# Three taps of one chunk's causal convolution, moved from VectorE to TensorE with diagonal matrices

## The edit

For the second chunk alone, TensorE adds the three taps to the bank as products with diagonal matrices, one for each block and tap. GpSimd builds the twelve matrices at its start from the identity and the tap weights. They lie in `w_gu`, the buffer of the experts' gate and up weights, so the first loads of those weights wait for the second chunk's convolution. VectorE's steps stay for the other chunks.

```diff
+        def conv_diag(b, tap):
+            return w_gu[:].rearrange("p s n -> p (s n)")[:, bass.ts(b * (TAPS - 1) + tap, P)]
...
+        diag_ready = sem("diag_ready")
...
                     sp.wait_ge(up_ready, m * PAIRS - (SLOTS - j) % SLOTS)
+                else:
+                    sp.wait_ge(conv_ready, 2 * DB)
                 sp.dma_start(w_gu[:, s, :], pair_w[bass.ds(j, 1), :, 0:GU].rearrange("a p n -> (a p) n")) \
                     .then_inc(gu_arrived[s], 16)
...
+            pool.wait_ge(ident_ready, 2)
+            pool.wait_ge(dve_setup, 1)
+            for b in range(DB):
+                for tap in range(TAPS - 1):
+                    nc.gpsimd.tensor_scalar(conv_diag(b, tap), ident[:], w_conv[:, b, tap:tap + 1], None, ALU.mult) \
+                        .then_inc(diag_ready, 1)
             make_dtu(0)
...
-                    if k == conv_slot:
+                    if k == conv_slot and c != 1:
                         dve.wait_ge(tap_ready, c * DB + b + 1)
...
+                    if c == 1 and k == conv_slots(c, b)[2]:
+                        pe.wait_ge(tap_ready, c * DB + b + 1)
+                        pe.wait_ge(diag_ready, DB * (TAPS - 1))
+                        for tap in range(TAPS - 1):
+                            last = mm(piece_bank(first + KH + b)[:], conv_diag(b, tap), u_raw[:, b, tap:tap + T],
+                                      start=False, stop=(tap == TAPS - 2), skip_group_check=True)
+                        last.then_inc(conv_ready, 1)
```

## The computation

```python
proj = jnp.einsum('blh,ph->blp', hidden_states, in_proj_w)
u, gate = jnp.split(proj, 2, axis=-1)
uc = jnp.swapaxes(u, 1, 2)
conv = jax.lax.conv_general_dilated(uc, conv_w, window_strides=(1,), padding=[(K - 1, 0)],
                                    dimension_numbers=('NCH', 'OIH', 'NCH'), feature_group_count=INTER)
u = jax.nn.silu(conv + conv_b[None, :, None])
...
def step(state, xs):
    dt_t, B_t, C_t, u_t = xs
    dA = jnp.exp(dt_t[:, :, None] * A[None])
    state = dA * state + (dt_t * u_t)[:, :, None] * B_t[:, None, :]
    y = jnp.einsum('bdn,bn->bd', state, C_t)
    return (state, y)
```

## The kernel as it stood

| what | value |
|---|---|
| time, median of 3 | 1167.91 us (1165.88 to 1168.69) |
| profiled execution, its own time | 1167.74 us |
| span of the profile | 1165.7 us |
| TensorE busy | 994.7 us, 85% |
| VectorE busy | 933.8 us, 80% |
| ScalarE busy | 399.8 us, 34% |
| GpSimd busy | 639.2 us, 55% |
| all 48 convolution steps of VectorE (L832) | 36.0 us |

### One profiled run, no edit

The page is one execution under the profiler, slowest core; times in us unless marked ns, Lnnn a source line. Parts: engine busy times, 40 slices in busy tenths (PEclk is TensorE's granted clock), DMA queues, the critical chain, the costliest instruction groups (busy, mean ns, idle before and its releaser), DMA issues.

```text
span 1165.7 us, 10797 instructions
## 1 busy us (share of the span) xinstructions
PE 994.7 (85%) x2400; PEld 436.6 (37%) x2400; DVE 933.8 (80%) x1247; ACT 399.8 (34%) x645; POOL 639.2 (55%) x530
## 2 busy tenths in 40 slices
PE   6765677766998997977989987969999999999997
PEld 3422222332433433532433432623333345444443
DVE  4479999989999989789999989699999976333433
ACT  2353446242444652142444642143333322111111
POOL 0056978637867867257877867069888850000000
PEclk9777999888999998997999999989999999999999
DMA  4021112043554452332544542334565532434432
GB/s 150 1 66 54 59 59 70 6 122 113 136 139 136 131 161 71 119 95 98 150 126 127 161 135 90 96 108 141 153 167 149 166 112 69 137 120 135 126 122 68
DMA packets 84496, 129.44 MB, mean 111 GB/s; under 512 B 11740, under 2 KB 32860, under 8 KB 84324
## 3 DMA queue, kind: packets, MB, share of 16 engines
q1 hardware_dynamic: 84144, 128.41, 37.1%
q10 hardware_dynamic: 308, 0.54, 0.2%
HBM read 126.01 MB, written 2.90 MB: 111 GB/s over the span
## 4 chain that ended last, share of the span: by engine, by line
DVE 36%; PE 31%; issue 9%; ACT 2%; DVEq 1%; ACTq 0%
DVE states L896 11%; PE bank L1205 9%; PE bank L1194 8%; DVE d_bu L881 8%; PE bank L1183 7%; DVE bank L913 4%; DVE inter L923 3%; DVE act L904 3%; PE bank L1241 2%; ACT bank L588 1%; PE bank L1154 1%; DVE bank L832 1%; DVE dt L862 1%; PE bank L1178 1%; DVE z_gate L802 1%
## 5 line engine op out<-in xcount | busy, mean ns | idle before, releaser
L470 POOL TENSOR_TENSOR prod<-states,c_repl 128x512 f32<-128x512 f32 x256 | 354.0, 1388 | 215.6 <-DVE states L896 214.6
L896 DVE TENSOR_TENSOR_SCAN states<-bank,carry,d_bu 128x512 f32<-128x512 f32 x248 | 313.3, 1276 | 29.7 <-DVE d_bu L881 14.5
L588 ACT ACTIVATE bank<-dt,a_neg 128x512 f32<-128x512 f32 x256 | 176.2, 690 | 395.1 <-DVE states L896 394.9
L1194 PE MATMUL bank<-h_moe,w_gu 128*128 128x512 f32 x512 | 258.1, 628 | 57.9 <-DVE bank L913 57.7
L1183 PE MATMUL bank<-h_moe,w_gu 128*128 128x512 f32 x512 | 251.2, 614 | 9.8 <-issue 7.5
L479 POOL TENSOR_TENSOR y<-y,prod 128x512 f32<-128x512 f32 x192 | 245.7, 1280 | 17.5 <-ACT y L652 1.5
L1205 PE MATMUL bank<-inter,w_down 128*128 128x512 f32 (+1 forms) x528 | 248.3, 593 | 1.4 <-DVE inter L923 1.4
L1194 PEld LDWEIGHTS bank<-h_moe,w_gu 128*128 128x128 f32 x512 | 95.2, 195 | 203.5 <-DVE bank L913 105.2
L602 ACT ACTIVATE act<-bank 128x512 f32<-128x512 f32 x132 | 77.1, 584 | 229.6 <-PE bank L1183 206.8
L1183 PEld LDWEIGHTS bank<-h_moe,w_gu 128*128 128x128 f32 x512 | 97.6, 198 | 143.4 <-issue 126.6
L913 DVE TENSOR_TENSOR bank<-act,bank 128x512 f32<-128x512 f32 x132 | 91.8, 696 | 70.5 <-PE bank L1194 59.9
(11 more groups left out here) (129 smaller groups left out, 649.5 us busy)
## 6 DMA issues: line engine op xcount, KB each, us to landing
w_gu<-pair_w SPq DMA_DIRECT2D x132, 256.0 KB, 2.7
w_rep<-w_scratch SPq DMA_DIRECT2D x264, 128.0 KB, 3.0
w_down<-pair_w SPq DMA_DIRECT2D x132, 128.0 KB, 2.5
b_rep<-bc_scratch SPq DMA_DIRECT2D x64, 256.0 KB, 4.0
c_repl<-bc_scratch SPq DMA_DIRECT2D x64, 256.0 KB, 4.5
x_tok<-x_in SPq DMA_DIRECT2D x4, 512.0 KB, 3.5
out_dram<-x_mid SPq DMA_DIRECT2D x4, 512.0 KB, 3.1
w_in<-in_proj SPq DMA_DIRECT2D x1, 1024.0 KB, 6.7
```

The source lines that it names most:

```text
L470: nc.gpsimd.tensor_tensor(prod[:, r, e, :], states[:, hf, d, :], c_repl[:, hf, :], ALU.mult).then_inc(prod_done[hf], 1)
L588: nc.scalar.activation(da_bank(p, i, e)[:], dt[p % 2][:, d, :], ACT.Exp, scale=a_neg[:, d, bass.ds(i * HALVES + c // 2, 1)]).then_inc(da_r ...
L896: v.tensor_tensor_scan(states[:, hf, d, :], da_bank(p, i, e)[:], d_input[:, e, :], carry[:, d, bass.ds(i * HALVES + hf, 1)], ALU.mult, ALU ...
L1194: last = mm(up_ps[:], w_gu[:, s, k * 2 * P + P:(k + 1) * 2 * P], h_moe[:, k, :], start=(k == 0), stop=(k == KH - 1))
```

## On the chip

The edit hardly moved the run time (-0.4%).

The changed kernel takes 1162.59 us (median of 6 runs, 1159.20 to 1163.12) against 1166.77 us before (6 runs, 1164.29 to 1168.69): ratio 0.996, 95% interval 0.9943 to 0.9978. The profiled execution took 1159.20 us, with a span of 1157.4 us.

The account below looks back on a forecast made before the run. VectorE was taken to set the pace in the first scan, with GpSimd the next limit. 1167.9 - 9.0 (removed steps) + 1.0 (GpSimd lag) = 1159.9 us, range 1157.0 to 1164.6 us.

Parts of the forecast that it names:

- one term of the sum: First scan: the 1 us charged for GpSimd falling behind before a scan waits for it.
- VectorE sets the pace and 9.0 us leave the path: First scan: VectorE busy 39.67 of 40.00 us; its twelve convolution steps, 749 ns each, all lie on the path.
- TensorE takes the twelve products for some 11 us without delaying anyone: 120 to 166 us: about 0.95 us per product; buffers and decay banks absorb a lag of one or two microseconds.
- the products won the clock back: TensorE, first scan: new products fill idle time before slow sums, so the clock wins some of their 11 us back.
- The feared slow case: TensorE stays at low clock, products cost 21.5 us, ScalarE and scans wait 10.8 us: 1178.7 us; slower given 0.07.
- GpSimd costs 1.0 us, by a lag until a scan waits for it: First scan: GpSimd, 35.0 + 4.7 us of 46, can fall behind about two quarters, then catches up; 1 us charged.
- The diagonals are free, and so is the later load of the weights: Prologue: diagonals built while GpSimd waits, nothing charged; the later weight load waits for a convolution long done.

Follow-up runs that it names:

- the second set: Changed kernel unaltered, measured again beside the follow-up experiments, against the kernel before: 1161.05 us (7 runs) against 1167.17 us (22 runs), ratio 0.9949.

## Afterwards

### Why the prediction was right in direction and range, and where its sum failed

The prediction said 1159.9 us, 8 us less than before, in a range of 1157.0 to 1164.6 us. The kernel took 1162.59 us in the first set of runs and 1161.05 us in the second, 4.2 and 6.1 us less than before. Both 95% intervals of the ratio to before, 0.9943 to 0.9978 and 0.9922 to 0.9976, hold the 5.9 us that the traces show in the first round, where the change acts: from the start of its first `d_bu` (VectorE's product of `dtu` and B that the scans take in) to that of its last one it took 138.1 us before and 132.3 us after. The range held by its width, as one term of the sum was a third of what it came to.

**Main cause.** VectorE lost 8.9 us of convolution steps from a stretch that it sets alone, and got 3.0 us back as longer `d_bu` multiplications. Those with both inputs in SBUF grew from 57.5 to 60.4 us in all. Nearly all of the first round's start beside a GpSimd instruction that reads SBUF, before the change as after it, and end about 1.1 us behind its end; in the convolution's stretch 0.25 to 0.34 us of it was left before, and up to 1.03 us after, and one `d_bu` of 2.31 us had a whole product to outlast. With GpSimd's products cut to an eighth around the convolution, the round of the changed kernel fell from 132.3 to 129.1 us, and that of the kernel before only from 138.1 to 137.0 us.

- **VectorE sets the pace and 9.0 us leave the path: right.** From start to start it was 8.9 us. VectorE stayed busy 39.66 of 40 us.
- **TensorE takes the twelve products for some 11 us without delaying anyone: right.** They took 11.2 us, and the first idle gap that they filled had been followed by slow sums: 3.59 us before, 1.88 us after, with the granted clock at 1.00 instead of 0.91 from 130 to 170 us. With the taps left out on both engines the round was 132.33 us, no shorter. The clock was 1.00 there as well, and sums behind 3.70 us of idleness took 1.96 us, so that the products won the clock back is not shown. The feared slow case, TensorE at the low clock and the kernel at 1178.7 us, did not come.
- **GpSimd costs 1.0 us, by a lag until a scan waits for it: the step that failed.** No scan waited: VectorE's waits between 60 and 212 us are the same 1.6 and 1.1 us before and after. The cost was 3.0 us instead of 1.0, and it lay inside VectorE's own instructions. Nor was all of GpSimd's 35.0 us of products from 120 to 166 us before the change its own work: at the 1.26 us of a product alone the 21 would take 26.5 us, by estimate. The page of before had a sign of it that was not used: mean 1437 ns for `d_bu` with both inputs in SBUF and 1212 ns with one in PSUM.
- **The removed steps were harmless neighbours: not thought of.** They read one input from PSUM and took 725 to 757 ns whatever GpSimd did. While they ran, GpSimd got on with its work, and the next `d_bu` met the last 0.25 to 0.34 us of an instruction. Taking them out brings the `d_bu` closer together, and GpSimd, idle for 3.5 us of 46 instead of 8.6, has more of its instruction left when one starts.
- **The diagonals are free, and so is the later load of the weights: right.** GpSimd built the twelve matrices from 13.5 us on in 6.97 us, with nothing else to do until 68 us, and the six steps of the first chunk's convolution that ran in part beside it took 4.58 us before and after. The first load of the weights was issued 24.0 us behind the round's last `d_bu` in both first traces, and the stretch between the first two rounds took 37.73 us in both. In a second execution of the changed kernel it took 40.76 us, as TensorE's output product of the Mamba block took 3.0 us longer there.

The sum with the measured sizes is 1166.77 - 8.9 + 3.0 = 1160.9 us, 1.7 us under the median of the first set; from the 1167.17 us of the second set it is 1161.3 us, 0.2 us over that set's median. The rest is within the spread of single runs, 1155.42 to 1164.71 us for the changed kernel, which is wider than the gain.

The Trainium skill, page SBUF — State Buffer, sections SBUF: two separate sides and Who interferes with whom, says that a VectorE instruction with two SBUF inputs contends with a GpSimd instruction that reads SBUF, that the one issued first keeps the port for its whole length, and that one SBUF input at most doesn't contend. The traces agree: `d_bu` from two SBUF inputs took 1.19 to 3.33 us and beside a GpSimd instruction ended about 1.1 us behind its end, while the scans, with one input in PSUM, took 1.25 to 1.28 us in the whole first round.

### What to carry to other kernels

When work leaves a saturated VectorE, list what is left by where its inputs lie: instructions with two SBUF inputs can come to meet more of GpSimd's, and GpSimd's load per microsecond rises as the stretch shrinks. A gain of this kind is best read from the start of one repeated instruction before and after, since the runs' totals spread by more than the gain. Products put into TensorE's gaps cost nothing here, as the round was as long without them; whether they pay for a part of themselves through the clock is not shown.

### What was not expected of the hardware

- A `d_bu` that began 0.10 us behind a GpSimd instruction of 2.35 us took 3.33 us, nearly three times its undisturbed 1.20 us. It works the other way, too: GpSimd's product beside a running `d_bu` took 2.25 us in the changed kernel, alone 1.26 us.
- TensorE's clock differs between executions of one program with the same gap in front. The 32 records of the Mamba block's output product, behind 3.00 us of idleness both times, took 7.17 us in one execution of the changed kernel, at a granted clock of 1.00, and 10.21 us in another, at 0.70:

```profile
218.88 7.17 PE L1260 MATMUL bank<-w_out,tmp_c 128*128 128x256 f32 x32 [3.00 <-DVE tmp_c L954]
```

```profile
219.63 10.21 PE L1260 MATMUL bank<-w_out,tmp_c 128*128 128x256 f32 x32 [3.00 <-DVE tmp_c L954]
```

- The first execution of the changed kernel was 8.3 us shorter in span than the one before, though the change gave 5.9 us. Of the rest, 0.7 us lay ahead of the first `d_bu` (73.45 and 72.71 us), and 1.7 us behind the last one (224.8 and 223.1 us to the end), where the granted clock was 0.97 before and 1.00 after over 60 us. Neither is the change's: in a second execution of the changed kernel the two were 73.55 and 224.5 us, and in one of the kernel before with GpSimd's work cut 73.06 and 223.1 us.
